# A four-layer graph network kernel: table loads split in halves over one or two queues, and projections unrolled to constant addresses

**Profile.** The page is one execution under the profiler, slowest core; times in us unless marked ns, Lnnn a source line. Parts: engine busy times, 40 slices in busy tenths (PEclk is TensorE's granted clock), DMA queues, the critical chain, the costliest instruction groups (busy, mean ns, idle before and its releaser), DMA issues. The chain is left out here.

```text
span 4867.7 us, 91404 instructions
## 1 busy us (share of the span) xinstructions
PE 3424.7 (70%) x30194; PEld 2902.9 (60%) x30195; DVE 2602.4 (53%) x5663; ACT 1662.6 (34%) x3760; POOL 1865.1 (38%) x1956
## 2 busy tenths in 40 slices
PE   0021002888887359999999647984599999999995
PEld 0021001887777338888888536873277777777774
DVE  3058998665555670000000161106588888888888
ACT  0021000444433145000000020003188888888885
POOL 1027777777770000000000000001276666666663
PEclk9998556999999779999999878997799999999998
DMA  9935333333333223333333226980344444444444
GB/s 348 430 118 165 122 121 102 122 124 119 115 110 109 54 89 114 130 111 113 123 111 111 94 68 213 317 284 2 99 136 135 135 133 135 135 133 135 133 136 100
DMA packets 342863, 679.40 MB, mean 140 GB/s; under 512 B 67077, under 2 KB 269103, under 8 KB 313311
## 3 DMA queue, kind: packets, MB, share of 16 engines
q1 hardware_dynamic: 251982, 369.70, 23.9%
q10 hardware_dynamic: 19186, 187.67, 10.0%
q0 software_dynamic: 71456, 118.57, 9.3%
HBM read 536.86 MB, written 138.88 MB: 139 GB/s over the span
## 5 line engine op out<-in xcount | busy, mean ns | idle before, releaser
L937 PE MATMUL s1n_sums_ps<-weigh_pieces,s1n_blocks 128*128 128x258 bf16 x8550 | 972.8, 276 | 139.0 <-DVEq L1523 129.8
L1311 POOL DMA_INDIRECT s_rows<-b_rows,step_src x888 | 904.8, 1019 | 398.3 <-issue 237.3
L937 PEld LDWEIGHTS s1n_sums_ps<-weigh_pieces,s1n_blocks 128*128 128x128 bf16 x8550 | 839.6, 98 | 272.0 <-DVEq L1523 132.2
L740 POOL DMA_INDIRECT blocks<-b_value,b_place x831 | 848.3, 1021 | 271.2 <-issue 251.8
L800 PE MATMUL b_sums_ps<-m_pieces,b_turned 128*128 128x128 bf16 x8550 | 488.8, 220 | 363.7 <-DVE x_one L729 363.7
L800 PEld LDWEIGHTS b_sums_ps<-m_pieces,b_turned 128*128 128x128 bf16 x8550 | 481.8, 98 | 363.8 <-issue 363.8
L773 ACT ACTIVATE b_turned<-b_turned_ps 128x1024 bf16<-128x1024 bf16 x399 | 336.3, 954 | 977.0 <-PE b_turned_ps L787 787.6
L729 DVE TENSOR_TENSOR x_one<-x_one,b_sums_ps 128x512 f32<-128x512 f32 (+1 forms) x741 | 478.0, 668 | 330.7 <-PE b_sums_ps L800 330.7
L451 ACT ACTIVATE xt<-p_turned 128x128 f32<-128x128 f32 (+2 forms) x200 | 68.7, 356 | 1401.1 <-PE p_turned L423 1400.7
L1426 PE MATMUL s_z_ps<-l_nodes,l_acc 128*128 x1776 | 500.8, 405 | 44.3
L1411 PE MATMUL s_z_ps<-w,s_edge 128*128 128x256 f32 x1776 | 468.4, 386 | 74.3 <-issue 42.0
(11 more groups left out here) (219 smaller groups left out, 4405.3 us busy)
## 6 DMA issues: line engine op xcount, KB each, us to landing
blocks<-zeros ACTq DMA_DIRECT2D x57, 1600.0 KB, 38.5
b_blocks<-blocks ACTq DMA_DIRECT2D x57, 1600.0 KB
s1n_blocks<-blocks SPq DMA_DIRECT2D x57, 1600.0 KB, 6.8
s_blocks<-blocks SPq DMA_DIRECT2D x57, 1600.0 KB, 8.2
s_edge<-edge_attr SPq DMA_DIRECT2D x888, 64.0 KB, 2.0
b_keys<-key_rows SPq DMA_DIRECT2D x104, 512.0 KB, 3.8
s_rows<-b_rows,step_src POOLq DMA_INDIRECT x888, 2.8
blocks<-b_value,b_place POOLq DMA_INDIRECT x831
```

The lines of the kernel that those rows point to most:

```text
L740: pool.indirect_dma_start(flat, bass.IndirectOffsetOnAxis(ap=place[:, t:t + 1], axis=0), value[:, t:t + 1], None).then_inc(placed[b % 4], 16)
L937: last = nc.tensor.matmul(sums_ps[j % SUM_SLOTS][:], blocks[:, j % BLOCK_SLOTS, k, :], pieces[:, k, e, :], start=(k == 0 and e == 0), stop ...
L1311: pool.indirect_dma_start(rows[:, u, :], None, mem.b_rows, bass.IndirectOffsetOnAxis(ap=mem.step_src[:, STEPS * g + u:STEPS * g + u + 1], ...
```

**Starting point.**

- median of 3 runs: 4871.45 us (4868.06 to 4873.35)
- the profiled execution: 4869.53 us, span 4867.7 us from first to last instruction
- p0, p1, p2, p3 in the span: 231 to 302, 2785 to 2851, 3296 to 3352, 3425 to 3483 us
- phase_dense of layer 1, of layer 2: 1727 to 2749, 2902 to 3274 us
- busy share of PE, DVE, ACT, POOL: 70%, 53%, 34%, 38%

**Computes.**

```python
# layer 0: messages = x[col] @ W.T + b, times agg_weight, summed by row
out = segment_sum((einsum('ei,oi->eo', x[col], W) + b) * agg_weight, row)
# layer 1: two edge softmaxes, weighted sums of feat[src] by dst, three products
h = neigh_homo @ W_homo + b_homo + (neigh_hete @ W_hete + b_hete)
out = feat @ W_self + b_self + h
# layer 2: mean over the neighbours, one product with 3 * 128 columns, tanh, norm
h = msg_sum / maximum(deg, 1.0)[:, None]
out = tanh(concatenate([feats, h, feats], 1) @ W.T + b); out = out / norm(out)
# layer 3: gate and core on every edge
msg = sigmoid(z @ W_f + b_f) * softplus(z @ W_s + b_s)   # z = [x[dst], x[src], edge_attr]
out = x + segment_sum(msg, dst)
```

**Modification.** Two things. In `phase_dense` each window's load becomes two DMAs, of blocks 0 to 24 (near) and 25 to 49 (far), so that a partition's piece is 6.4 KB; PE waits for 32 increments. In layer 1 SP issues both, one after the other; in layer 2 SP issues the near half and ACT the far half into its own queue, each behind its own wait for the slot. In `phase_project` the loops are written out: 50 windows with constant addresses, no staging tile, no part for POOL, none for DVE ahead of `finish`; PE transposes from the sources themselves.

```diff
--- before.py
+++ after.py
@@ -68,8 +68,7 @@
         self.turn = ctx.enter_context(nc.semaphore("turn"))
 
         self.projection = sems(nc, ctx, *("project_" + s for s in (
-            "transposed", "copied", "summed", "sums_free", "prepared", "first_staged", "others_staged",
-            "staged_free")))
+            "transposed", "copied", "summed", "sums_free", "prepared")))
         self.projections = 0
         self.norm = sems(nc, ctx, *("norm_" + s for s in ("step", "centred", "squared", "var_made", "sigma_made", "normed")))
         self.norms = 0
@@ -393,93 +392,53 @@
             return [ctx.enter_context(nc.psum_tensor(f"{name}_{tag}{s}", shape, F32)) for s in range(2)]
 
         turned, sums = ps("turned", [P, len(sources), P]), ps("sums", [P, width])
-
-        staged = ctx.enter_context(nc.sbuf_tensor(f"{name}_staged", [P, 2, len(sources), P], F32))
-        transposed, copied, summed, sums_free, prepared, first_staged, others_staged, staged_free = mem.projection
+        transposed, copied, summed, sums_free, prepared = mem.projection
         before = WINDOWS * mem.projections
         mem.projections += 1
-        passes = WINDOWS // 2
+        call = mem.projections
         with nc.Block() as block:
-            @block.gpsimd
-            def _(pool):
-                pool.wait_ge(prepared, mem.projections)
-                with pool.Fori(0, passes) as i:
-                    for s in range(2):
-
-                        pool.wait_ge(staged_free, before + 2 * i + s + 1)
-                        pool.sem_inc(mem.turn, 1)
-                        pool.tensor_copy(staged[:, s, 0:1, :], sources[0][:, bass.ds(2 * i + s, 1), :]
-                                         ).then_inc(first_staged, 1)
-
             @block.tensor
             def _(pe):
-                if before == 0:
-                    pe.sem_inc(staged_free, 2)
-
-                def turn(w, s):
-                    pe.wait_ge(first_staged, before + w + 1)
-                    pe.wait_ge(others_staged, before + w + 1)
-                    for j in range(len(sources)):
-                        last = nc.tensor.transpose(turned[s][:, j, :], staged[:, s, j, :], mem.ident[:])
+                def turn(w):
+                    if w >= 2:
+                        pe.wait_ge(copied, before + w - 1)
+                    for j, source in enumerate(sources):
+                        last = nc.tensor.transpose(turned[w % 2][:, j, :], source[:, w, :], mem.ident[:])
                     last.then_inc(transposed, 1)
 
-                def multiply(w, s):
+                def multiply(w):
                     pe.wait_ge(copied, before + w + 1)
-                    pe.wait_ge(sums_free, before + w + 1)
+                    if w >= 2:
+                        pe.wait_ge(sums_free, before + w - 1)
                     for k, (j, weight) in enumerate(products):
-                        last = nc.tensor.matmul(sums[s][:], mem.xt[:, s, j, :], weight,
+                        last = nc.tensor.matmul(sums[w % 2][:], mem.xt[:, w % 2, j, :], weight,
                                                 start=(k == 0), stop=(k == len(products) - 1))
                     last.then_inc(summed, 1)
 
-
-                turn(0, 0)
-                with pe.Fori(0, passes - 1) as i:
-                    for s in range(2):
-                        turn(2 * i + s + 1, 1 - s)
-                        multiply(2 * i + s, s)
-                turn(WINDOWS - 1, 1)
-                multiply(WINDOWS - 2, 0)
-                multiply(WINDOWS - 1, 1)
+                pe.wait_ge(prepared, call)
+                turn(0)
+                for w in range(1, WINDOWS):
+                    turn(w)
+                    multiply(w - 1)
+                multiply(WINDOWS - 1)
 
             @block.scalar
             def _(act):
-                with act.Fori(0, passes) as i:
-                    for s in range(2):
-
-                        act.wait_ge(transposed, before + 2 * i + s + 1)
-                        act.sem_inc(staged_free, 1)
-                        nc.scalar.activation(mem.xt[:, s, 0:len(sources), :], turned[s][:],
-                                             ACT.Copy).then_inc(copied, 1)
+                for w in range(WINDOWS):
+                    act.wait_ge(transposed, before + w + 1)
+                    if w >= 2:
+                        act.wait_ge(summed, before + w - 1)
+                    nc.scalar.activation(mem.xt[:, w % 2, 0:len(sources), :], turned[w % 2][:],
+                                         ACT.Copy).then_inc(copied, 1)
 
             @block.vector
             def _(dve):
-                def stage(w, s):
-                    if len(sources) == 1:
-                        dve.sem_inc(others_staged, 1)
-                        return
-
-                    dve.wait_ge(staged_free, before + w + 1)
-                    for j, source in enumerate(sources[1:], 1):
-                        last = nc.vector.tensor_copy(staged[:, s, j:j + 1, :], source[:, bass.ds(w, 1), :])
-                    last.then_inc(others_staged, 1)
-
-                def finish_pass(i):
-                    for s in range(2):
-                        dve.wait_ge(summed, before + 2 * i + s + 1)
-                        finish(dve, 2 * i + s, sums[s]).then_inc(sums_free, 1)
-
                 if prepare:
                     prepare(dve)
                 dve.sem_inc(prepared, 1)
-                if before == 0:
-                    dve.sem_inc(sums_free, 2)
-                for s in range(2):
-                    stage(s, s)
-                with dve.Fori(0, passes - 1) as i:
-                    for s in range(2):
-                        stage(2 * i + 2 + s, s)
-                    finish_pass(i)
-                finish_pass(passes - 1)
+                for w in range(WINDOWS):
+                    dve.wait_ge(summed, before + w + 1)
+                    finish(dve, w, sums[w % 2]).then_inc(sums_free, 1)
 
 
 CHUNK = 10
@@ -879,7 +838,12 @@
                 for j, w in enumerate(order):
                     if j >= BLOCK_SLOTS:
                         sp.wait_ge(summed, j - BLOCK_SLOTS + 1)
-                    sp.dma_start(blocks[:, j % BLOCK_SLOTS], block_window(mem, w)).then_inc(blocks_in[j % BLOCK_SLOTS], 16)
+                    near, far = slice(0, WINDOWS // 2), slice(WINDOWS // 2, WINDOWS)
+                    sp.dma_start(blocks[:, j % BLOCK_SLOTS, near], block_window(mem, w)[:, near]
+                                 ).then_inc(blocks_in[j % BLOCK_SLOTS], 16)
+                    if beside:
+                        sp.dma_start(blocks[:, j % BLOCK_SLOTS, far], block_window(mem, w)[:, far]
+                                     ).then_inc(blocks_in[j % BLOCK_SLOTS], 16)
                     if j >= LAG:
                         load_rows(j - LAG)
                     if j >= LAG + 1:
@@ -890,8 +854,15 @@
                 store_rows(WINDOWS - 1)
                 sp.wait_ge(stored, 16 * WINDOWS)
 
-            if beside:
-                block.scalar(beside)
+            def load_far(act):
+                far = slice(WINDOWS // 2, WINDOWS)
+                for j, w in enumerate(order):
+                    if j >= BLOCK_SLOTS:
+                        act.wait_ge(summed, j - BLOCK_SLOTS + 1)
+                    act.dma_start(blocks[:, j % BLOCK_SLOTS, far], block_window(mem, w)[:, far]
+                                  ).then_inc(blocks_in[j % BLOCK_SLOTS], 16)
+
+            block.scalar(beside or load_far)
 
             @block.vector
             def _(dve):
@@ -944,12 +915,12 @@
                         pe.wait_ge(prepared, k // DENSE_CHUNK + 1)
                     for j in range(TOGETHER):
                         if k == 0:
-                            pe.wait_ge(blocks_in[j], 16)
+                            pe.wait_ge(blocks_in[j], 32)
                         last = multiply(j, k)
                         if k == WINDOWS - 1:
                             last.then_inc(summed, 1)
                 for j in range(TOGETHER, ALL_WINDOWS):
-                    pe.wait_ge(blocks_in[j % BLOCK_SLOTS], 16 * (j // BLOCK_SLOTS + 1))
+                    pe.wait_ge(blocks_in[j % BLOCK_SLOTS], 32 * (j // BLOCK_SLOTS + 1))
                     if j >= SUM_SLOTS:
                         pe.wait_ge(copied, j + 1 - SUM_SLOTS)
                     for k in range(WINDOWS):
```

**Forecast.** No engine bounds the whole: phases stand behind barriers. Savings 39 + 9.6 + 6.8 + 4.3 - 0.5 + 0 = 59.2 us take the profiled 4869.53 to 4810.3; the median lies 1.9 above, 4812, range 4796 to 4831.

**Effect.** Faster: a run takes 1.3% less time than it did.

The changed kernel takes **4809.65 us** (median of 4 runs, 4805.9 to 4810.33), the kernel before, run beside it on the same chip, 4872.4 us (4 runs, 4868.06 to 4873.66): the ratio is 0.9871, with a 95% interval of 0.9854 to 0.9888. The prediction said 4812 in a range of 4796 to 4831. The profiled execution has a span of 4808.2 us, 59.5 less than before, and the sum of the prediction was 59.2. That the two agree so well is partly luck, as the stages show.

The account below looks back on a forecast made before the run.

Parts of the forecast that it names:

- p0: First projection: loop, POOL's copies and 24 table loads go, saving 39 us, the middle of 35.1 and 42.9.
- Behind p0: Stretch after p0: zero writes are over before POOL's scatter needs them, so the earlier start meets no new wait.
- p1 and p2: Second and third projections: written out, every window takes the short distance, 1.03 and 0.92 us, saving 9.6 and 6.8 us.
- p3: Fourth projection: the pace becomes 0.99 us a window, held by DVE's way back, saving 4.3 us.
- Layer 1: Layer 1's dense sums: SP issues 57 more DMAs, the second half later at three waits, losing 0.5 us.
- Layer 2: Layer 2's dense sums: 1.9 us less after the row load against zero to 5.8 lost beside scatters, taken as 0.
- The signs of being wrong: Wrong if projections show issue-released idle time, p0's pace leaves 0.48 to 0.65 us, or PE waits for halves in layer 2.
- (1): PE in p0 stays at the slow pace: 3.9 us less saved, total 4816 us, chance 0.17.
- (2): Layer 2's dense sums: the second queue brings bandwidth, waits of 12.9 + 1.9 us go, total 4797 us, chance 0.08.
- (3): p0: fetching written-out code behind the zero writes stalls once for 17.7 us, total 4830 us, chance 0.08.
- (4): p0: ACT still loads the table for every window, some 82 us, total 4862 us, no change, chance 0.03.
- (5): Layer 2's steady state: 6.4 KB packets from two queues cost more DMA time, 86 us lost, total 4898 us, chance 0.04.

Follow-up runs that it names:

- e3: Kernel before with one small ACT copy ahead of p0's loop, so the table is loaded there; loops and staging kept: 4836.31 us, ratio 0.9925.
- e7: Changed kernel with PE transposing two windows ahead in the projections and four buffers for transpositions, copies and sums: 4805.87 us, ratio 0.9863.
- e10: Changed kernel with the zero writes of the last 6 of 57 windows issued only behind the gather of the messages: 4784.29 us, ratio 0.9824.
- e12: e11 with the zero writes of the last 6 windows issued late as well: 4775.17 us, ratio 0.9807.
- e6: Changed kernel with four sum buffers in the projections in place of two: 4807.1 us, ratio 0.9865.
- e1: Changed kernel's projections with the dense sums of the kernel before (whole windows, SP alone): 4811.02 us, ratio 0.9872.
- e5: Changed kernel, but ACT holds the far half of window 11 and all after it until POOL's seven scatters are done: 4808.07 us, ratio 0.9869.
- e2: Kernel before with only the halves in the dense sums, in layer 2 over two queues: 4874.61 us, ratio 1.0006.
- e9: Changed kernel's projections; dense sums with whole windows, in layer 2 issued by ACT alone, and six sum buffers in place of four: 4804.81 us, ratio 0.9864.
- e11: The projections of e7 and the dense sums of e9 together: 4802.98 us, ratio 0.9864.
- e13: e12 with 16 of the 57 zero writes late, issued as soon as the message store has landed, on another chip: 4775.7 us, ratio 0.9776.
- e4: Changed kernel, but SP issues both halves in layer 2 too: 4804.89 us, ratio 0.9868.

**Why the prediction was right, and where it was not.**

As in the prediction, the terms are savings: a negative one is time lost.

**p0: predicted 39, measured 42.4.** The mechanism held: one table load, a fast and a slow pace. The term was undersized since I took the middle between an end with the slow pace (35.1) and one with the fast (42.9). In the trace ten windows ran at the slow pace, where that end had six, and the other forty at the fast one; but the first product came earlier. The slow pace was 0.68 for 0.65 forecast, the fast 0.50 for 0.48, and the table load did not wait for the first transposition, which brought the first product at 1.6 us behind DVE's start and not at 2.6. e3 splits the term: 34.8 us for the table loads and the shorter durations that came with them, 7.6 for loop and staging. The 24 x 1.28 = 30.7 us of the prediction were only the first part of that.

The Trainium skill ("TensorE: Matmul & The Clock Gate", What's actually happening) has the engine throttled until activity releases it. The trace agrees in its durations: 0.42 at 60% busy before, 0.42 and then 0.27 at 87% after, 0.30 at 94% in e3, while the row of the granted clock says 1.00 in all of them.

**Behind p0: predicted "the earlier start meets no new wait", measured +4.6. This is the step that failed.** I had named the zero writes and the scatter into the table, and found that the scatter comes later, which is so. I had not asked what else issues a DMA in between: the message store, behind which stand POOL's gather and DVE. It landed in 17.9 us instead of 12.8, DVE waited 4.6, and the sum of p0's two stages is 37.8 less, not 42.4. In e7, where p0 ends earlier still, the store takes 25.7 and DVE waits 9.8. That the zero writes' data is the cause, the rates above show, and so does the order of the runs by the time from the end of ACT's last zero write in its queue to the store: after 36.8 us (e3) it lands in 12.7 and DVE does not wait, after 29.2 (the changed kernel) in 17.9, after 21.6 (e7) in 25.7. In e10 and e12 the zero writes moved along with p0, and the wait stayed. No run left p0 where it is with fewer zero bytes in front of it.

The Trainium skill ("DMA: Bandwidth & Descriptors", Queues, rings and completion order) says that each DMA engine goes round its queues packet by packet. By that alone the store would move beside the zero writes. The rates leave room for a small part of it only, and no run here measured the packets, so the trace neither confirms the rule nor speaks against it.

**p1 and p2: predicted 9.6 and 6.8, measured 11.5 and 8.9.** The paces were forecast as 1.03 and 0.92 from distances of the old loop and came out as 1.00 and 0.89; 0.03 x 50 is 1.5 us each. The rest is the start of a call, whose staging copy I had counted at zero.

**p3: predicted 4.3, measured 2.8.** (0.09 x 47 is 4.2; that changes nothing.) The right mechanism, DVE's way back through two sum buffers, gave 0.99 by my sum and 1.02 in the trace; e6 shows that it is this, by taking it away (0.97).

**Layer 1: predicted -0.5, measured -1.5**, but in one execution, and e1 without the halves has 1024.3. Nothing can be said of it but that it is small.

**Layer 2: predicted 0 with ends +2 and -4, measured -2.7.** Both sides of that sum were there. After the row load 1.6 us less were needed (7.24 to 5.62; 1.9 forecast), and the scatters took 3.9 more (0 to 5.8 forecast). e5 shows that the three far halves are the cause. The net loss of some 2 us is within the ends, and the ten traces under e5 have it as well; e2's whole time does not resolve it.

**The sum.** p0 and behind it came to 37.8 for 39, p1 to p3 to 23.2 for 20.7, the dense sums to -4.2 for -0.5, start and rest to 2.7 for 0: together 59.5 for 59.2. Four errors of 1 to 4 us cancel, and that is luck.

**The signs of being wrong.** Two of them did appear, and neither touched the time. Idle time released by issue is there in p3: PE's weight loads wait 17.0 us for it in 48 pieces, where it was 10.1 in 47 before. PE itself has no gap there (45.00 of 45 us). And the pace of p0 was to lie in 0.48 to 0.65: its first ten windows have 0.68, the mean of all is 0.53. PE waits for no halves in layer 2's steady state.

**The rivals.** (1), p0 at the slow pace, fell by its distance of 0.99 for two windows. (2), bandwidth from the second queue: PE's wait for layer 2's loads is 94.3 us where it was 92.4, and e2 gains nothing. (3), code to be fetched behind the zero writes: the ten slow windows are slow in every operation of PE, and no gap has a place in p0's timeline. (4), a table load for each window: there is one. (5), a DMA-bound steady state: PE is busy 50.00 of 50, at a DMA share of 0.96.

**What to carry to other kernels.**

In this kernel an activation that stood in a hardware loop, with its table not yet loaded, loaded it again in each of the 25 passes; one cheap use ahead of the loop took 34.8 us off p0, and most of what writing out four projections brought. Before a stage is moved forward, list every DMA that it or the next one issues and look at what the DMA engines still have to move at its new place: 5 to 10 us came back as DVE's wait for a store that landed later. And look at what holds the start of a stage before speeding it up: p0 stood behind the mere issue of zero writes that nothing needed before 327 us, and moving six of them gave 23 to 25 us, more than a third of what the whole change did.

**What had not been expected of the hardware.**

ACT's issue of 57 writes of 1.6 MB is held back by the data: in the changed kernel the last one took 3.31 us of ACT's queue, each lands a median 38.9 us after its issue, and a barrier behind the issue waits although nothing waits for the data. POOL's scatters, each behind the landing of the one before, take 30.1 to 32.0 us for the seven without and 35.4 to 36.0 with three halves of 0.8 MB beside them, 42.5 to 44.3 with loads running on (e9, e11, e12, e13). The three halves cost the chain 3.9 us against the kernel before and up to 5.9 against e4, about what they take by themselves (3 x 1.9). The clock row is no witness for p0: it reads 1.00 where PE is idle, where transpositions take 0.42 us and where they take 0.27.
